# First batch's masked weight by input-feature halves: another order of loads, mixing, bias products and apply matmuls

### What is the reference?

```python
# layer 0: y is cond_8, weight (8, 256, 256), mask (256, 256)
w_bot = einsum('bg,got->bot', y, weight * mask[None])
x = x + einsum('bnt,bot->bno', x, w_bot) + bias
# layer 1
x = x + (einsum('btc,oc->bto', x, W_base) + b_base) + lora * SCALING
# layer 2: one expert per batch
x = x + (silu(x @ wu.T + bu) * (x @ wg.T + bg)) @ wd.T + bd
# layer 3: top 2 of 8 experts, weighted, and a shared MLP
x = x + sum_e we * (gelu(x @ g_e) * (x @ u_e)) @ d_e + shared_mlp(x)
```

### What does the change do?

The raw weight is kept as [half, group, output] and loaded by halves: half 0 in two loads of four groups, half 1 in loads of four, three and one group. The mask comes behind the first load and the base weight behind the second. VectorE mixes half 0 whole, masks it, then mixes half 1; TensorE mixes, finishes and merges half 0 and then half 1, with the base products of the bias in two parts between. In `apply_products` (all batches) the order is changed so that five matmuls of bank 0 and two of bank 1 precede the rest, with the low part of the weight ahead of the low part of x. ScalarE stores the turned mask ahead of its Silu table load, and rounds the first half of the merged weight ahead of the second half of x.

```diff
-W0_LOADS = ((0, 2), (2, 4), (4, 6), (6, 8))
+W0_LOADS = ((0, 0, 4), (0, 4, 8), (1, 0, 4), (1, 4, 7), (1, 7, 8))
-LEAD_STEPS = len(DVE_GROUPS) + 1
+LEAD_STEPS = KD * len(DVE_GROUPS)
-        w0_raw = sb("w0_raw", [P, G, KD, D])
+        w0_raw = sb("w0_raw", [P, KD, G, D])
...
-        def mix_group(g, m):
+        def w0_load_of(m, g):
+            for i, (half, g0, g1) in enumerate(W0_LOADS):
+                if half == m and g0 <= g < g1:
+                    return i
+        def mix_group(pe, g, m):
+            pe.wait_ge(w0_loaded[w0_load_of(m, g)], 16)
...
# apply_products, in order (wait, then matmuls); hh = high_high and so on
-            hh(0,0) hh(1,0) | x_split 0: hl(0,0) hl(1,0) | weff_split 0: lh(0,0)
-            | weff_high 1, x_high 1: hh(0,1) | weff_split 1: lh(0,1) | x_split 1: hl(0,1) -> app_done
-            lh(1,0) hh(1,1) lh(1,1) hl(1,1) -> app_done
+            hh(0,0) hh(1,0) | weff_split 0: lh(0,0) lh(1,0) | x_split 0: hl(0,0)
+            | weff_high 1, x_high 1: hh(0,1) | x_split 1: hl(0,1) | weff_split 1: lh(0,1) -> app_done
+            hl(1,0) hh(1,1) hl(1,1) lh(1,1) -> app_done
...
-        def w0_lead(dve, groups):
+        def w0_lead(dve, m, groups):
             for g in groups:
...
+                dve.wait_ge(w0_loaded[w0_load_of(m, g)], 16)
                 if g > 0:
-                    dve.wait_ge(w0_step, DVE_GROUPS.index(g))
-                if g != DVE_GROUPS[-1]:
-                    add_group(g, slice(0, KD)).then_inc(w0_step, 1)
-                else:
-                    for m in range(KD):
-                        add_group(g, slice(m, m + 1)).then_inc(w0_step, 1)
+                    dve.wait_ge(w0_step, m * len(DVE_GROUPS) + DVE_GROUPS.index(g))
+                add_group(g, slice(m, m + 1)).then_inc(w0_step, 1)
...
-                sp.dma_start(w0_raw[:, g0:g1, :], w0[:, g0:g1, :]).then_inc(w0_loaded[i], 16)
+                sp.dma_start(w0_raw[:, m, g0:g1, :], w0[:, g0:g1, m, :]).then_inc(w0_loaded[i], 16)
...
# SyncE queue
-            load_w0(0); load_w0(1); mask; load_w0(2); base; load_w0(3); x 0; x 1
+            load_w0(0); mask; load_w0(1); base; load_w0(2); load_w0(3); load_w0(4); x 0; x 1
...
# TensorE
-            mix_group(3, both); turn_mask; b0_lora_products; mix_group(5, both)
-            bias_lora_products; bias_base_products(both)
-            for m: mix_group(7, m); mix_rest(m)
-            for m: merged_products(m)
-            apply_products(0)
+            mix_group(3, 0); turn_mask; b0_lora_products; mix_group(5, 0); mix_group(7, 0); mix_rest(0)
+            bias_lora_products; bias_base_products(0); merged_products(0)
+            mix_group(3, 1); mix_group(5, 1); mix_group(7, 1); mix_rest(1)
+            bias_base_products(1); merged_products(1)
+            apply_products(0)
...
# ScalarE
-            Silu table load; store mask_t
-            round_x(0); round_x(1); high_weff(0); high_weff(1)
+            store mask_t; Silu table load
+            round_x(0); high_weff(0); round_x(1); high_weff(1)
...
# VectorE
-            w0_lead((0, 1, 2)); w0_lead((4,)); from_b0; first_w1; w0_lead((6,))
-            mask_first(0); input_low(0); mask_first(1)
-            add_weff(0); input_low(1); add_weff(1); low_weff(0); low_weff(1)
+            w0_lead(0, (0, 1, 2)); w0_lead(0, (4, 6)); from_b0; first_w1; mask_first(0)
+            w0_lead(1, (0, 1, 2)); w0_lead(1, (4, 6))
+            add_weff(0); mask_first(1); low_weff(0); input_low(0); add_weff(1); input_low(1); low_weff(1)
```

More of the change, by code:

```diff
@@ L352, in bias_lora_products, with bias_base_products @@
                                  start=m == 0, stop=False, skip_group_check=True)
-        def bias_base_products(pe, ps):
+        def bias_base_products(pe, ps, m):
             pe.wait_ge(base_loaded, 16)
-            for m in range(KD):
[L358 to L362, removed]
+            for k in range(KD):
+                last = nc.tensor.matmul(bias_cols(ps, m), base_sb[:, k * D + m * P:k * D + (m + 1) * P],
+                                        bias0_cols(k), start=False, stop=m == KD - 1 and k == KD - 1,
+                                        skip_group_check=True)
+            last.then_inc(bias_summed, 1)
         def turn_mask(pe, ps):
@@ L374, in mix_cols @@
             return aux_ps[m][:, m * D + k * P:m * D + (k + 1) * P]
-        def mix_group(g, m):
+        def w0_load_of(m, g):
[4 more added lines that the diff above has]
+            pe.wait_ge(w0_loaded[w0_load_of(m, g)], 16)
             for k in range(KD):
-                nc.tensor.matmul(mix_cols(m, k), w0_raw[:, g, m, k * P:(k + 1) * P],
+                nc.tensor.matmul(mix_cols(m, k), w0_raw[:, m, g, k * P:(k + 1) * P],
                                  scaled[:, PE_GROUPS.index(g), :], start=g == PE_GROUPS[0] and k == 0, stop=False,
@@ L383, in mix_rest @@
         def mix_rest(pe, m):
-            pe.wait_ge(w0_step, len(DVE_GROUPS) + m)
+            pe.wait_ge(w0_step, len(DVE_GROUPS) * (m + 1))
             for k in range(KD):
@@ L388, in mix_rest @@
                                         start=False, stop=k == KD - 1, skip_group_check=True)
[L389 to L396, removed]
             last.then_inc(w0_turned, 1)
@@ L424, in high_low, with low_high @@
             def high_low(m, k):
-                return nc.tensor.matmul(aux_ps[m][:, :], weff_h[:, k, cols(m)], xf_l[:, 0, k, :], start=False,
+                nc.tensor.matmul(aux_ps[m][:, :], weff_h[:, k, cols(m)], xf_l[:, 0, k, :], start=False, stop=False)
+            def low_high(m, k):
+                return nc.tensor.matmul(aux_ps[m][:, :], weff_l[:, k, cols(m)], xf_h[:, 0, k, :], start=False,
                                         stop=k == KD - 1)
-            def low_high(m, k):
-                nc.tensor.matmul(aux_ps[m][:, :], weff_l[:, k, cols(m)], xf_h[:, 0, k, :], start=False, stop=False)
             pe.wait_ge(weff_high, KD * b + 1)
@@ L432, in apply_products @@
             high_high(1, 0)
+            pe.wait_ge(weff_split, KD * b + 1)
+            low_high(0, 0)
+            low_high(1, 0)
             pe.wait_ge(x_split, x_no(b, 0, 0) + 1)
             high_low(0, 0)
-            high_low(1, 0)
-            pe.wait_ge(weff_split, KD * b + 1)
-            low_high(0, 0)
             pe.wait_ge(weff_high, KD * b + KD)
@@ L440, in apply_products @@
             high_high(0, 1)
+            pe.wait_ge(x_split, x_no(b, 0, 1) + 1)
+            high_low(0, 1)
             pe.wait_ge(weff_split, KD * b + KD)
[L442 to L445, removed]
+            low_high(0, 1).then_inc(app_done, 1)
+            high_low(1, 0)
             high_high(1, 1)
-            low_high(1, 1)
-            high_low(1, 1).then_inc(app_done, 1)
+            high_low(1, 1)
+            low_high(1, 1).then_inc(app_done, 1)
         def unit_weights(kind, i, q):
@@ L631, in add_group @@
             if g == 0:
-                return nc.vector.tensor_scalar(w0_sum[:, part, :], w0_raw[:, g, part, :], c, None, ALU.mult)
+                return nc.vector.tensor_scalar(w0_sum[:, part, :], w0_raw[:, part, g, :], c, None, ALU.mult)
             return nc.vector.scalar_tensor_tensor(
-                out=w0_sum[:, part, :], in0=w0_raw[:, g, part, :], scalar=c, in1=w0_sum[:, part, :],
+                out=w0_sum[:, part, :], in0=w0_raw[:, part, g, :], scalar=c, in1=w0_sum[:, part, :],
                 op0=ALU.mult, op1=ALU.add)
@@ L654, in turn_blocks @@
                 .then_inc(blocks_turned, 1)
-        def w0_lead(dve, groups):
+        def w0_lead(dve, m, groups):
             for g in groups:
-                for i, (g0, _) in enumerate(W0_LOADS):
-                    if g == g0:
-                        dve.wait_ge(w0_loaded[i], 16)
+                dve.wait_ge(w0_loaded[w0_load_of(m, g)], 16)
                 if g > 0:
-                    dve.wait_ge(w0_step, DVE_GROUPS.index(g))
-                if g != DVE_GROUPS[-1]:
-                    add_group(g, slice(0, KD)).then_inc(w0_step, 1)
-                else:
-                    for m in range(KD):
-                        add_group(g, slice(m, m + 1)).then_inc(w0_step, 1)
+                    dve.wait_ge(w0_step, m * len(DVE_GROUPS) + DVE_GROUPS.index(g))
+                add_group(g, slice(m, m + 1)).then_inc(w0_step, 1)
         def scale_identities(dve):
@@ L748, in load_w0 @@
             def load_w0(i):
-                g0, g1 = W0_LOADS[i]
-                sp.dma_start(w0_raw[:, g0:g1, :], w0[:, g0:g1, :]).then_inc(w0_loaded[i], 16)
+                m, g0, g1 = W0_LOADS[i]
+                sp.dma_start(w0_raw[:, m, g0:g1, :], w0[:, g0:g1, m, :]).then_inc(w0_loaded[i], 16)
             sp.dma_start(tab_sb[:, :, :], tab).then_inc(tab_loaded, 16)
             load_w0(0)
+            sp.dma_start(const_sb[:, C_MASK:C_W], consts[:, LORA + C_MASK:LORA + C_W]).then_inc(mask_loaded, 16)
             load_w0(1)
-            sp.dma_start(const_sb[:, C_MASK:C_W], consts[:, LORA + C_MASK:LORA + C_W]).then_inc(mask_loaded, 16)
```

(47 more changed lines are left out.)

### What does the profiler show before the change?

The page is one execution under the profiler, slowest core; times in us unless marked ns, Lnnn a source line. Parts: engine busy times, 40 slices in busy tenths (PEclk is TensorE's granted clock), DMA queues, the critical chain, the costliest instruction groups (busy, mean ns, idle before and its releaser), DMA issues.

```text
span 494.7 us, 6573 instructions
## 1 busy us (share of the span) xinstructions
PE 489.3 (99%) x2202; PEld 404.4 (82%) x2202; DVE 360.0 (73%) x584; ACT 176.5 (36%) x272; POOL 2.2 (0%) x8
## 2 busy tenths in 40 slices
PE   7999999999999999999999999999999999999997
PEld 6788888888888888888888888888888888888886
DVE  4887999668776879775868678867676764666664
ACT  5646233335342333323543323332534122333330
POOL 0010000000000000000000000000000000000000
PEclk9999999999999999999999999999999999999999
DMA  8823421511313102322323110252122200130001
GB/s 291 352 93 116 125 71 55 194 71 64 129 64 106 43 0 69 96 112 70 121 76 115 42 42 16 64 167 93 64 97 94 90 18 1 64 123 6 0 1 43
DMA packets 17010, 42.74 MB, mean 86 GB/s; under 512 B 8672, under 2 KB 8928, under 8 KB 16992
## 3 DMA queue, kind: packets, MB, share of 16 engines
q1 hardware_dynamic: 15120, 38.58, 22.7%
q10 hardware_dynamic: 1872, 3.93, 2.3%
HBM read 39.62 MB, written 2.10 MB: 84 GB/s over the span
## 4 chain that ended last, share of the span: by engine, by line
PE 97%; DMA 1%; DVE 0%; SPq 0%; issue 0%; DVEq 0%
PE act_ps L220 10%; PE act_ps L222 10%; PE lin_ps L220 10%; PE lin_ps L222 10%; PE act_ps L221 10%; PE lin_ps L221 10%; PE out_ps L222 9%; PE out_ps L220 9%; PE out_ps L221 9%; PE aux_ps L222 2%; PE aux_ps L220 2%; PE aux_ps L221 2%; DMA w_raw<-w_dram 1%; PE aux_ps L423 1%; PE aux_ps L428 1%; PE aux_ps L425 1%
## 5 line engine op out<-in xcount | busy, mean ns | idle before, releaser
L499 ACT ACTIVATE act_out<-act_ps 128x512 f32<-128x512 f32 x96 | 57.4, 598 | 246.3 <-PE act_ps L222 238.9
L559 DVE SCALAR_TENSOR_TENSOR hid_f<-act_out,cur_mix,lin_ps 128x512 f32<-128x512 f32 x64 | 47.7, 746 | 67.9 <-PE lin_ps L222 67.9
L572 DVE TENSOR_TENSOR hid_l<-hid_f,hid_h 128x512 fp32r<-128x512 f32 x112 | 77.5, 692 | 3.9
L474 DVE TENSOR_TENSOR ring_l<-raw,ring_h 128x768 fp32r<-128x768 f32 x80 | 76.1, 951 | 0.1
L468 ACT ACTIVATE ring_h<-raw 128x768 fp32r<-128x768 f32 x80 | 66.8, 838 | 0.0
L570 DVE CAST hid_h<-hid_f 128x512 fp32r<-128x512 f32 x112 | 47.9, 427 | 5.0 <-DVE hid_f L556 0.7
L220 PE MATMUL act_ps<-x_h,ring_h 128*128 128x512 f32 x128 | 49.9, 390 | 0.0
L221 PE MATMUL act_ps<-x_h,ring_l 128*128 128x512 f32 x128 | 49.8, 389 | 0.0
L222 PE MATMUL act_ps<-x_l,ring_h 128*128 128x512 f32 x128 | 49.8, 389 | 0.0
L220 PE MATMUL lin_ps<-x_h,ring_h 128*128 128x512 f32 x128 | 49.8, 389 | 0.0
L221 PE MATMUL lin_ps<-x_h,ring_l 128*128 128x512 f32 x128 | 49.8, 389 | 0.0
(11 more groups left out here) (191 smaller groups left out, 822.2 us busy)
## 6 DMA issues: line engine op xcount, KB each, us to landing
raw<-w_dram SPq DMA_DIRECT2D x44, 768.0 KB, 4.3
w_raw<-w_dram SPq DMA_DIRECT2D x4, 512.0 KB, 7.2
out_dram<-out_sb ACTq DMA_DIRECT2D x7, 256.0 KB, 2.0
x_f<-x_dram ACTq DMA_DIRECT2D x3, 512.0 KB, 4.0
w_t<-w_blocks SPq DMA_DIRECT2D x48, 16.0 KB, 1.8
x_f<-x_dram SPq DMA_DIRECT2D x2, 256.0 KB, 9.2
const_sb<-consts_dram SPq DMA_DIRECT2D x1, 258.0 KB, 6.8
out_sb<-consts_dram ACTq DMA_DIRECT2D x1, 256.0 KB, 3.0
```

Of the source, the lines that this page charges most:

```text
L474: eng.tensor_tensor(l, src, h.bitcast(F32), ALU.subtract).then_inc(weight_split, 1)
L499: nc.scalar.activation(act_out[:, par, :], act_ps[par][:, :], ACT.Gelu_apprx_tanh).then_inc(act_done, 1)
L559: ins = nc.vector.scalar_tensor_tensor(out=hid_f[:, par, :], in0=act_out[:, par, :], scalar=cur_mix[:, e:e + 1], in1=lin_ps[par][:, :], op ...
L572: nc.vector.tensor_tensor(hid_l[:, buf, :], hid_f[:, par, :], hid_h[:, buf, :].bitcast(F32), ALU.subtract).then_inc(hid_split, 1)
```

### How long did it take before?

| what | before |
|---|---|
| median of 3 runs | 496.85 us |
| profiled execution: its own time / its span | 496.46 / 494.7 us |
| PE (TensorE matmul) busy | 489.3 us (99%) |
| PEld (weight load) busy | 404.4 us (82%) |
| DVE (VectorE) busy | 360.0 us (73%) |
| ACT (ScalarE) busy | 176.5 us (36%) |
| chain that ended last | PE 97%, DMA 1% |
| DMA | 42.74 MB, mean 86 GB/s |

### What was predicted before the run?

TensorE was taken to bound the kernel from 8.4 us on, with only the front changing: first layer-2 matmul at about 18.8 instead of 19.64 us, gain 0.8 to 0.9, so 496.85 - 0.85 = 496.0 us, range 494.5 to 498.0.

### What happened to the run time?

Run time stayed within half a per cent, down by 0.22%.

The changed kernel took 495.66 us (median of 22 runs, 495.37 to 496.15) beside 496.7 us of the kernel before (22 runs, median): ratio 0.9978, interval [0.9968, 0.9987]. One of the 22 runs before stood at 501.77 us; without it their median is 496.66 us. In a later experiment the same changed kernel took 495.44 us beside 495.81 us: ratio 0.9994 [0.9985, 1.0003]. So the kernel is faster by 1.0 us in the first set and by an amount that can't be told from zero in the second; why is part of what follows.

What follows compares the result with a forecast made beforehand.

Steps and rivals of the forecast that it cites:

- Before, the last landing leads to the apply: Front of the old kernel: the last raw-weight landing at 12.20 us leads through group 6 to the first apply matmul at 16.52.
- After, x heads the chain: Front of the changed kernel: x lands at 13.73 us, is rounded in 0.64, and TensorE starts at 14.8, 1.7 us earlier.
- The VectorE sequence behind the first rounded weight half: Front, VectorE: five passes in a row, 14.8 + 2.64 = 17.4 us, put layer 2 at about 18.8 instead of 19.64.
- Everything behind is TensorE-bound and shifts with it: Kernel behind the front: TensorE sets the pace, so all of it shifts with the gain of 0.8 to 0.9 us.
- The feared price of 1 KB pieces: Raw-weight loads: at 312 instead of 413 GB/s x lands 1.6 us later, time 497.6 us; chance about one in three.
- the DMA shares: Front of the kernel: the 16 DMA engines are full, at shares 1.04 and 1.03, so landings set the pace.

### Why the prediction came out as it did

Predicted were 496.0 us and a gain of 0.8 to 0.9 us; measured were 495.66 us and 1.0 us. The time was right; two steps of the way to it were not, and that their errors did not reach the time is in part luck.

**The main cause.** Before the change the low part of x's first half stood ahead of the mask of weight half 1 in VectorE's program. x was loaded behind the last raw-weight load, so in each of three traces VectorE idled (0.20, 0.60 and 0.14 us) until x had landed and been rounded, and TensorE's first layer-2 matmul came 5.91, 5.92 and 5.92 us behind the landing of x (13.73, 13.52 and 13.23 us). After the change VectorE mixes and masks half 0 of the weight as soon as the second raw-weight load is there, no instruction waits for the loads of half 1, and x arrives while VectorE is busy (its passes for half 1 run until 13.4 us, x landed at 12.69). So the first layer-2 matmul comes 10.2 us behind the second load: 10.20, 10.21, 10.17 and 10.18 us in four traces with that load landing at 8.2 to 8.7 us. Everything behind shifts with that matmul: 475.1 us from there to the end in both kernels.

**"Before, the last landing leads to the apply": failed.** The prediction had the last raw-weight load (12.20 us) at the head of the chain before the change. Three traces of the old kernel gave 7.44, 7.83 and 7.35 us from that landing to layer 2, no constant, while x gave one. A row of the first of these traces told it: the low part of x waited 0.20 us for ScalarE, and the mask of half 1 (15.00) followed right behind.

```profile
14.39 0.69 DVE L576 TENSOR_TENSOR xf_l<-x_f,xf_h 128x512 fp32r<-128x512 f32 x1 [0.20 <-ACT xf_h L503]
```

With 256 KB put on the queue ahead of the last raw-weight load of the old kernel, x happened to land early, and the load led instead, 7.05 us ahead of layer 2.

**"After, x heads the chain": failed.** The prediction said that x, landing at 13.73 us and rounded at 14.4, would head the chain after the change. It landed at 12.69, and it heads nothing: with 256 KB more ahead of it x landed at 13.55 us, and the first layer-2 matmul stayed 10.18 us behind the second load; the kernel took 495.56 us. The prediction had left out the work for half 1. VectorE makes five passes that each need the last one's result, 0.59 us from start to start (0.46 for the first), where two passes that do not need each other took 0.44 each before the change. They ended at 13.4 us; the mask followed at 14.20, and TensorE's merge of half 1, which stands ahead of the apply in its program, ran from 14.68. So the first apply matmul ran at 15.46, not at the predicted 14.8. Leaving one of the five passes out brought layer 2 forward by only 0.20 us, since TensorE's own part of the mix then ended last and let the mask start only 0.22 us sooner.

**The VectorE sequence behind the first rounded weight half: its end was right, in part by luck.** The prediction had VectorE's two low parts of the weight, two of x and the sum of half 1 set the pace, with passes until 17.4 us and layer 2 at about 18.8; the last low part ran until 17.20 and layer 2 started at 18.64. But the sequence started at 14.54 behind the mask of half 1, not at 14.8 behind x, and it holds a wait of 0.29 us for TensorE's merge. TensorE's own matmuls take about as long: in the chain of waits the apply matmuls follow each other from 15.81 us on at 0.23 us each, and only the two that wait for ScalarE and VectorE take 0.31 and 0.26 us of it, so these waits cost about 0.1 us. The first apply matmul's error of 0.66 us did not reach layer 2 because the two ways end so close together.

**"Everything behind is TensorE-bound and shifts with it": right.** Ten of eleven traces have 475.0 to 475.2 us behind the first layer-2 matmul.

**The feared price of 1 KB pieces: not there.** With the array laid out so that every load reads whole rows the kernel took 495.41 us beside 495.44 us with pieces, on one chip, and the second load landed at 8.41 and 8.23 us. The Trainium skill, DMA: Bandwidth & Descriptors, section Specifications, has transfers at line rate from 512 B up; these landings agree for pieces of 1 KB. The prediction gave this price one chance in three. Beside it the prediction gave the DMA shares from 10.30 to 12.20 and from 12.20 to 13.70 us as 1.04 and 1.03; the trace has 1.07 and 1.04. No term of its sum hangs on that.

**What each part was worth.** With the loads and the mixing by halves alone, and the apply and its order as before, the kernel took 495.82 us, ratio 0.9988 [0.9979, 0.9997]; the new apply order adds 0.22 us to that by the trace, and in the same rounds the changed kernel with 256 KB ahead of x took 495.56 us. Alone in the old kernel the new apply order was of no use (496.82 us, ratio 1.0007 [0.9997, 1.0017]): VectorE then summed half 1 at 17.86 us, behind a wait of 0.48 us and two low parts, and it took 3.72 us from the first apply matmul to layer 2, where three traces of the old kernel have 3.06 to 3.39.

**The size of the gain depends on landings.** The changed kernel took 495.66 and 495.44 us in two sets of runs, the old one 496.7 and 495.81 us, with runs of the old one from 495.0 to 497.2 us in the experiments. The old chain's head, x, landed between 13.23 and 13.73 us in three traces of the old kernel, the new chain's head between 8.23 and 8.70. That the old kernel's fastest runs are those in which the last raw-weight load and x came early fits this, but no trace caught one below 496.0 us, so it is not shown.

**What stays open.** No kernel was tried that only moves the low part of x behind the mask of half 1. If layer 2 then came 7.05 us behind the last raw-weight load, as in the one trace in which x was early, it would start at 19.25, 18.66 and 18.85 us with the landings of the three old traces, 0.39, 0.78 and 0.30 us sooner than it did. That is an estimate; by it a part of the gain could be had without the halves. Open too is why x landed at 12.29 to 12.77 us in five traces with the new loads and at 13.23 to 13.73 in three with the old, behind as many bytes; the changed kernel with x at 13.55 shows that its gain does not rest on it.

### What carries over to other kernels?

In the program of VectorE here, worked off in order, an instruction that needed the last thing loaded held up what stood behind it and had nothing to do with it. Look for a short idle before such an instruction even where a chain of waits names another engine. Two or three traces of the same kernel tell the head of a chain better than one: the distance that stays constant while landings move (here 5.92 us from x, 10.2 us from the second load) is the chain. An order of instructions is good for one pattern of arrivals: the apply order that won 0.2 us with halves won nothing without them.

### What did the runs show of the hardware?

- Landings of the same transfer move from run to run: the last raw-weight load of the old order at 11.61, 11.80 and 12.20 us in three traces of one kernel, and x between 1.43 and 1.91 us behind it. With 256 KB more on the queue x came only 0.62 us behind the load ahead of it. The transfers of one queue overlap: between 12.20 and 13.70 us of the first trace, from the last raw-weight load's landing to that of x, the DMA engines moved 413 GB/s or about 620 KB, and this half of x is 256 KB; the rest belongs to transfers behind it on the queue. The Trainium skill, DMA: Bandwidth & Descriptors, section Why a DMA increments its semaphore by 16 and not by 1, says that a transfer's engines finish independently and that its semaphore counts them; no run here shows the engines apart.
- A chain of VectorE passes that each read the last one's result costs more than the passes: passes of 256 columns were busy for 0.50 us and followed each other at 0.59 us, while two that did not need each other took 0.88 us together. The rest is issue time and a short queue instruction in the chain of waits.
